# A perceiver layer on one core: the centre term of a graph convolution moved into the PSUM accumulation, with a reordered last convolution, an expert choice by ranks, and matrix products whose results nobody uses

**Trace summary.** The page is one execution under the profiler, slowest core; times in us unless marked ns, Lnnn a source line. Parts: engine busy times, 40 slices in busy tenths (PEclk is TensorE's granted clock), DMA queues, the critical chain, the costliest instruction groups (busy, mean ns, idle before and its releaser), DMA issues. The chain is left out here.

```text
span 338.0 us, 8454 instructions
## 1 busy us (share of the span) xinstructions
PE 238.5 (71%) x3499; PEld 139.2 (41%) x3499; DVE 242.8 (72%) x681; ACT 109.2 (32%) x207; POOL 73.7 (22%) x67
## 2 busy tenths in 40 slices
PE   2101778187678886976898978999987895199671
PEld 2100327133445443743445654755643621065440
DVE  5888996958837789576897669798898662547143
ACT  7300355334244453264543245424433000000100
POOL 6000860631124320124410124321010000100000
PEclk9999999789679997697998597999999555569977
DMA  6700000263007430004530058640610074000000
GB/s 190 281 0 0 0 1 4 25 70 32 3 11 79 46 41 2 4 2 43 57 32 3 2 202 248 65 46 2 222 82 2 3 197 106 0 0 2 0 2 16
DMA packets 74786, 17.92 MB, mean 53 GB/s; under 512 B 72774, under 2 KB 73094, under 8 KB 73980
## 3 DMA queue, kind: packets, MB, share of 16 engines
q1 hardware_dynamic: 74076, 13.77, 22.0%
q10 hardware_dynamic: 672, 3.60, 2.9%
HBM read 12.69 MB, written 0.13 MB: 38 GB/s over the span
## 5 line engine op out<-in xcount | busy, mean ns | idle before, releaser
L1470 PE MATMUL v_ps<-qc,wv 128*128 128x512 f16 (+2 forms) x216 | 56.0, 391 | 5.4 <-DVE vt L983 4.2
L983 DVE STREAM_TRANSPOSE vt<-v_ps 128x512 f32<-128x512 f32 (+2 forms) x72 | 44.2, 643 | 8.7 <-PE v_ps L1470 8.0
L1496 PEld LDWEIGHTS z_ps<-px,vt 128*32 128x32 f32 (+1 forms) x1376 | 33.4, 135 | 26.1 <-issue 24.8
L1496 PE MATMUL z_ps<-px,vt 128*32 128x30 f32 (+1 forms) x1376 | 38.8, 219 | 4.4 <-ACT gc L597 2.0
L499 POOL TENSOR_TENSOR md<-mx,cst 128x440 f32<-128x440 f32 (+1 forms) x16 | 19.1, 1197 | 92.2 <-DVE mx L996 92.2
L398 POOL TENSOR_TENSOR qc<-fs,f 128x1320 f16<-128x1320 f32 (+1 forms) x12 | 30.0, 2500 | 33.7 <-DVE qc L1012 27.0
L641 ACT ACTIVATE px<-pn,cst 128x440 f32<-128x440 f32 (+1 forms) x48 | 27.9, 649 | 22.0 <-DVE pn L1036 22.0
L1470 PEld LDWEIGHTS v_ps<-qc,wv 128*128 128x128 bf16 x216 | 18.7, 103 | 25.0 <-issue 6.6
L1434 PE MATMUL s_ps<-qc,qbd 128*128 128x30 f16 x688 | 19.8, 176 | 9.8 <-DVE qbd L1026 7.0
L1434 PEld LDWEIGHTS s_ps<-qc,qbd 128*128 128x128 f16 x688 | 19.1, 96 | 15.7 <-issue 15.2
L994 DVE SCALAR_TENSOR_TENSOR sc<-s_ps,cst,sc 128x440 f32<-128x440 f32 (+1 forms) x32 | 21.1, 660 | 4.6 <-ACT sc L615 3.7
(11 more groups left out here) (278 smaller groups left out, 392.5 us busy)
## 6 DMA issues: line engine op xcount, KB each, us to landing
qbd<-qc SPq DMA_DIRECT2D x36, 88.0 KB, 3.9
gate_sb<-in_gate SPq DMA_DIRECT2D x1, 2496.0 KB, 9.2
qbd<-in_up SPq DMA_DIRECT2D x1, 2496.0 KB, 9.2
oh<-in_fuse ACTq DMA_DIRECT2D x1, 1792.0 KB, 7.2
qbd<-qc SPq DMA_DIRECT2D x16, 80.0 KB, 3.3
oh<-in_moe ACTq DMA_DIRECT2D x1, 1024.0 KB, 9.7
vt<-in_ffn2a SPq DMA_DIRECT2D x1, 1024.0 KB, 5.0
vt<-in_ffn2a SPq DMA_DIRECT2D x1, 896.0 KB, 9.6
```

What stands on the lines that cost most here:

```text
L983: v.transpose(view(vt, 0, P, at, [[oc, n], [1, SLOT]]), v_ps[:, (c % 2) * 512:(c % 2) * 512 + n * SLOT]).then_inc(vt_ready, 1)
L1470: last = mm(v_ps[:, (c % 2) * 512:(c % 2) * 512 + n * SLOT], wv[:, w:w + P], qc[:, o:o + n * SLOT], start=part == 0, stop=part == 2)
L1496: last = mm(z_ps[p0:p0 + oc, o:o + PB * K], w, px[:, a:a + PB * K], start=True, stop=True)
```

**Starting point.**

| | us |
|---|---|
| median of 3 runs | 337.28 (336.12 to 341.42) |
| the profiled execution | 339.92 |
| its span, first to last instruction | 338.0 |
| PE busy | 238.5 (71%) |
| DVE busy | 242.8 (72%) |
| ACT busy | 109.2 (32%) |
| POOL busy | 73.7 (22%) |
| mean granted clock of PE | 0.861 |

**Task.**

```python
def _get_graph_features(feats, inds_list, perm, W_lin, b_lin, k=K):   # K = 10 neighbours
    center = feats[:, :, None, :]
    for inds in inds_list:                                            # four orders of the points
        neigh = gather(feats, inds)
        gf = concatenate([broadcast_to(center, (B, N, k, C)), neigh - center], axis=-1)
    ...
    attn = softmax(scores, axis=-1)                                   # per head of 32 channels
    out = einsum('bhij,bjhd->bihd', attn, qh)
    return out @ W_lin.T + b_lin
...
h1 = einsum('oc,bnkc->bonk', W_conv1, g1)          # 32 output channels
h1 = lrelu(instance_norm(h1, (2, 3)))
feats1 = h1.max(axis=-1)                           # over the 10 neighbours
h2 = ... the same on feats1 with W_conv2           # 64 output channels
f3 = concatenate([feats, feats1, feats2], axis=1)
return lrelu(instance_norm(einsum('oc,bcn->bon', W_conv3, f3)))
```

```python
# third part, after a layer norm; xf is 64 x 512
h = relu(layernorm32(xf @ gw1.T + gb1) * ln_gamma + ln_beta)
gates = h @ gw2.T + gb2                            # 8 experts
top_v, top_i = top_k(gates, 2); top_g = softmax(top_v)
allowed = counts_of_picks <= capacity
out = xf @ weight.T + (low-rank terms of the picked experts)
```

**Patch.**

- The centre term is added inside the accumulation. `attend` first issues three matmuls per run (three bf16 digits of the weights, `wcparts`) on the 16-bit features `f16x`, whose access pattern repeats each point ten times; then the weighted values accumulate on top. In layer 0 that is 12 matmuls of 330 columns (300 in a block's last piece) ahead of j = 0; in layer 1 6 matmuls ahead of each third, of 240, 240 and 180 columns (120 in the last piece). `centre`, `centre_part`, `gc` and the second copy `f16f` go.
- ACT adds the bias as it copies `z_ps` to `hs` (Identity with a bias in place of Copy).
- `piece_tail` drops the sum `hb`, and `tail` shrinks to one aggregation. `split_weights` has one more split.
- `conv3` parts 0 and 1 alternate between the batches; part 2 of batch 0 moves from ahead of the last `average` to behind it.
- PE issues 18 unused bf16 matmuls of 512 columns between `conv3` and the transposes of the first layer norm, and 9 between the feed-forward part and the transposes of the second.
- The experts: the 32 columns for `h` are a matmul group of their own (`moe_h`), the 128 low-rank columns follow (`lora_in`); the norm of `h` takes fewer instructions, and the two picks come from ranks counted on an 8 by 8 comparison: four instructions that wait for one another and four that do not, where before ten waited for one another and a copy followed. The difference of the two best gates, which ACT's exponential needs, is taken ahead of that instead of behind it.

```diff
@@ ACT @@
-                link(act.activation(f16h[:], r_ps[:, :], ACT.Copy))
-                act.activation(f16f[:, 0:N], f16h[:], ACT.Copy).then_inc(rep_used, 1)
+                act.activation(f16x[:, at:at + N], r_ps[:, :], ACT.Copy).then_inc(rep_used, 1)
...
-                act.wait_ge(centre_ready, lb + 1)
...
-                act.activation(gc[:, b * 2 * PTS:b * 2 * PTS + w], z_ps[:, 0:w], ACT.Copy).then_inc(gc_ready, 1)
...
-                               view(z_ps, 0, P, 0, [[Z_HALF, 2], [1, n]]), ACT.Copy).then_inc(hs_ready, 1)
+                               view(z_ps, 0, P, 0, [[Z_HALF, 2], [1, n]]), ACT.Identity,
+                               bias=bv_sb[:, 1:2]).then_inc(hs_ready, 1)
@@ DVE piece_tail, tail @@
-                for t, op in ((hm, ALU.max), (hb, ALU.add)):
-                    mark(v.tensor_reduce(view(t, 0, P, p0, [[PTS, 1 + l], [1, n]]),
-                                         view(hs, 0, P, at, [[PTS * K, 1 + l], [K, n], [1, K]]), AX, op))
+                mark(v.tensor_reduce(view(hm, 0, P, p0, [[PTS, 1 + l], [1, n]]),
+                                     view(hs, 0, P, at, [[PTS * K, 1 + l], [K, n], [1, K]]), AX, ALU.max))
...
-                link(v.scalar_tensor_tensor(hu[:, 0:w], hb[:, 0:w], 1.0 / K, centre, ALU.mult, ALU.add))
...
+                v.bn_aggr(mv[:, 0:2], bst[:, 0:6 * records]).then_inc(stat_in, 1)
+                dve.wait_ge(stat_in, 2 * lb + 1)
@@ PE attend @@
-                    pe.wait_ge(gc_ready, 1 + sum(t_ + (t_ == FEATURES_AT[0]) < at for t_ in FEATURES_AT))
...
+                    pe.wait_ge(rep_used, 2 * (g // PIECES + 1))
...
+                    pe.wait_ge(fs_ready, 2 * sorts)
...
+                for part in range(3) if l == 1 or j == 0 else ():
+                    w = wcparts[:, part * 96 + 32 * l:part * 96 + 32 * l + oc]
+                    for run in range(side):
+                        p0 = oc * run
+                        dst = z_ps[p0:p0 + oc, 0:groups * PB * K] if l == 0 else \
+                            view(z_ps, p0, oc, 0, [[Z_HALF, 2], [1, groups * PB * K]])
+                        mm(dst, w, view(f16x, 0, P, first + run * PTS, [[2 * PTS, 1 + l], [1, groups * PB], [0, K]]),
+                           start=part == 0, stop=False)
...
-                    last = mm(z_ps[p0:p0 + oc, o:o + PB * K], w, px[:, a:a + PB * K], start=True, stop=True)
+                    last = mm(z_ps[p0:p0 + oc, o:o + PB * K], w, px[:, a:a + PB * K], start=False,
+                              stop=run >= RUNS - side and
+                              group == (0 if l == 0 else 4 * j) + groups - 1)
@@ PE, end @@
-                    conv3(0, [0, 1, 2])
-                    conv3(1, [0, 1])
+                    for j in range(2):
+                        for b in range(B):
+                            conv3(b, [j])
+            conv3(0, [2])
             conv3(1, [2]).then_inc(h3_ready, 1)
+            def idle_products(n):
+
+                for i in range(n):
+                    mm(banks[6], rhs2[:, 0:P], rhs2[:, :], start=True, stop=True)
+
+            pe.wait_ge(log_ready, STEPS)
+            idle_products(18)
             pe.wait_ge(xn_ready, 1)
...
             down(1).then_inc(y_ready, 1)
+            idle_products(9)
             pe.wait_ge(xn2_ready, 1)
...
-                last = mm(banks[0][0:T, 0:E * R + 32], xnT[:, k, :], moe1_sb[:, k * moe1_w:(k + 1) * moe1_w],
+                last = mm(banks[3][0:T, 0:32], xnT[:, k, :], moe1_sb[:, k * moe1_w + E * R:(k + 1) * moe1_w],
                           start=k == 0, stop=k == NK - 1)
             last.then_inc(moe_h, 1)
+            for k in range(NK):
+                last = mm(banks[0][0:T, 0:E * R], xnT[:, k, :], moe1_sb[:, k * moe1_w:k * moe1_w + E * R],
+                          start=k == 0, stop=k == NK - 1)
+            last.then_inc(lora_in, 1)
@@ DVE, experts @@
-            for k in range(2):
-                link(v.tensor_scalar(eq, gt, top[:, k:k + 1], None, ALU.is_equal))
-                if k == 1:
-                    link(v.tensor_tensor(eq, eq, free, ALU.mult))
-                link(v.tensor_tensor(pk, eq, rev, ALU.mult))
...
-            v.tensor_copy(mo[:, 110:126], one).then_inc(picks_ready, 1)
-            v.tensor_tensor(mo[:, 199:200], top[:, 1:2], top[:, 0:1], ALU.subtract).then_inc(top_exp_in, 1)
+            v.tensor_tensor(mo[:, 199:200], top[:, 1:2], top[:, 0:1], ALU.subtract).then_inc(top_exp_in, 1)
...
+            link(v.tensor_tensor(gap, view(mo, 0, T, 32, [[0, E], [1, E]]), view(mo, 0, T, 32, [[1, E], [0, E]]),
+                                 ALU.subtract))
...
+            link(v.scalar_tensor_tensor(win, gap, 0.0, win, ALU.is_gt, ALU.add))
+            link(v.tensor_reduce(mo[:, 48:56], win, AX, ALU.add))
```

More of the change, by code:

```diff
@@ L260, in perceiver_layer @@
         rst = sb("rst", [T, 16])
+        below = sb("below", [T, E * E])
         s_ps = ctx.enter_context(nc.psum_tensor("s_ps", [P, 3 * 512], F32))
@@ L652, in evacuate @@
                         n = GROUPS[r] * PB * K
-                        act.activation(hs[:, lb * PTS * K + at:lb * PTS * K + at + n], z_ps[:, 0:n], ACT.Copy)\
+                        act.activation(hs[:, lb * PTS * K + at:lb * PTS * K + at + n], z_ps[:, 0:n], ACT.Identity,
+                                       bias=bv_sb[:, 0:1])\
                            .then_inc(hs_ready, 1)
@@ L963, in split_weights @@
             def split_weights():
-                link(split([wparts[:, i * 96:(i + 1) * 96] for i in range(3)],
-                           [frest[:, i * P:i * P + 96] for i in range(2)], wnb[:]))
+                for parts, src in ((wcparts, wc_sb), (wparts, wnb)):
+                    link(split([parts[:, i * 96:(i + 1) * 96] for i in range(3)],
+                               [frest[:, i * P:i * P + 96] for i in range(2)], src[:]))
                 for half in range(3):
@@ L1228, in _ @@
             v.tensor_scalar(h3, x1, rst[:, 12:13], rst[:, 13:14], ALU.subtract, ALU.mult).then_inc(xn_ready, 1)
+            mark(v.tensor_tensor(below[:, :].rearrange("p (a b) -> p a b", a=E),
+                                 view(rowc_sb, 0, T, 96 + E, [[0, E], [1, E]]),
+                                 view(rowc_sb, 0, T, 96 + E, [[1, E], [0, E]]), ALU.is_gt))
             dve.wait_ge(gp_ready, 1)
@@ L1408, in sort_features @@
                 last.then_inc(sorted_ready, 1)
-            def centre(lb):
-                l = lb // B
-                if lb == 1:
-                    pe.wait_ge(hs_ready, chunks_before(pieces_up_to(FEATURES_AT[0] - 2)))
-                pe.wait_ge(rep_used, 2 * (lb + 1))
-                pe.wait_ge(fs_ready, 2 * (lb + 1))
-                oc = OUT_CH[l]
-                side = P // oc
-                for q in range(PIECES):
-                    p0, o = oc * (q % side), (q // side) * PTS
-                    last = mm(z_ps[p0:p0 + oc, o:o + PTS], wn_sb[:, l, 0:oc], f16f[:, q * PTS:(q + 1) * PTS],
-                              start=True, stop=True)
-                last.then_inc(centre_ready, 1)
             def scores(g):
@@ L1483, in attend @@
                     pe.wait_ge(vt_ready, value_chunks(g + 1))
-                    pe.wait_ge(gc_ready, 1 + sum(t_ + (t_ == FEATURES_AT[0]) < at for t_ in FEATURES_AT))
-                    if at - 1 == FEATURES_AT[0]:
-                        pe.wait_ge(fs_ready, 4)
+                    pe.wait_ge(rep_used, 2 * (g // PIECES + 1))
+                    sorts = 1 + sum(t_ + (t_ == FEATURES_AT[0]) < at or t_ == FEATURES_AT[0] == at - 1
+                                    for t_ in FEATURES_AT)
+                    pe.wait_ge(fs_ready, 2 * sorts)
                 if i >= 1:
@@ L1489, in attend @@
                 t0, n = third(g, j)
+                b, r = g // PIECES % B, g % PIECES
+                groups = GROUPS[r] if l == 0 else n // RUNS
+                first = b * PIECES * PTS + (r * GROUPS[0] + (0 if l == 0 else 4 * j)) * PB
+                for part in range(3) if l == 1 or j == 0 else ():
[6 more added lines that the diff above has]
+                           start=part == 0, stop=False)
                 for t in range(t0, t0 + n):
@@ L1511, in average @@
                 pe.wait_ge(stat_in, 2 * lb + r + 1)
-                mm(mt_ps[:, 440:441], const(f"mean{lb // B}"), mv[:, 2:3], start=True, stop=True)\
+                mm(mt_ps[:, 440:441], const(f"mean{lb // B}"), mv[:, 2 * r:2 * r + 1], start=True, stop=True)\
                     .then_inc(stat_mean, 1)
@@ L1529, in _ @@
             later_differences(1)
-            centre(0)
             pe.wait_ge(wv_ready, 12)
@@ L1599, in _ @@
                     gather(feats)
-                if urgent:
-                    centre(feats)
-                elif t - 1 == FEATURES_AT[0]:
-                    centre(1)
                 if tail == 2 * B - 1:
```

85 lines of the change are left out of this document (28 added, 57 removed).

**Forecast.** PE was taken as the bound in layer 1, nearly level with DVE in layer 0, with one chain from 272 us on. The terms summed to -9.8 us, taken off the 337.28 us median: 327.5 us, range 318.5 to 335.

**After the run.** Faster: a run takes 4.1% less time than it did.

The kernel after takes 322.85 us (median of 4 runs) beside 337.03 us of the kernel before on the same chip: a ratio of 0.9586, with a 95% interval of 0.9558 to 0.9613. The forecast was 327.5 us; rival 1, in which the clock doesn't fall at 261 us, gave 321.3. The profiled execution of after took 322.9 us, its span is 320.3 us, its mean granted clock 0.921. The two spans lie 17.7 us apart and the medians 14.2, because executions of before differ (of 13 in a later series six took 334.8 to 337.1 us and seven 338.4 to 339.6) and its profiled one, with 339.92 us, is among the longer.

The account below looks back on a forecast made before the run.

Parts of the forecast that it names:

- rival 1: Clock does not fall at 261 us after PE's idle gap in step 17; 321.3 us, chance 28%.
- rival 3: Unused products neither raise the clock before the feed-forward part nor hold it to the experts; 334.9 us, chance 12%.
- Rival 2: Centre matmuls of different column groups do not overlap; +14.3 us, 341.8 us, chance 7%.
- Rival 4: Weight loads of the column groups stand alone, not hidden under matmuls; 5 us, 332.5 us, chance 5%.
- Steps 3 to 10 without 7: Attention steps where added centre matmuls count against DVE's dropped second reduction and PE's waits; +0.8 us.
- Step 7: End of block 0: DVE's shorter statistics let PE start the average earlier, and DVE takes the mean up sooner; -2.5 us.
- Steps 11 to 16: Attention steps taken as PE bound, so the extra centre matmuls count, less some gaps; +2.9 us.
- Step 17: DVE bound: two sums of 0.82 us go, extra matmuls fit PE's 2.47 us gap; -1.6 us.
- Step 18: Thirds and ACT's copies follow one another with PE at 1.2 GHz, so centre matmuls add +2.1 us.
- Convolution: Last convolution: alternating passes overlap, so `average` starts 5.0 us earlier, and one DVE wait (0.2) goes; -5.2 us.
- Feed-forward part: PE's work from 294.31 to 302.4 us then runs at 2.4 GHz; -3.8 us.
- experts: Nine products hold the clock, matmuls for `h` shrink (-1.5), picks (-0.95) and exponential (-0.35) come sooner; sum -2.8 us.

Follow-up runs that it names:

- full_width: The kernel after with each centre matmul given 128 columns of weights into all 128 partitions instead of one column group; 335.79 us, ratio 0.9949.
- rest_only: The kernel before with the alternating convolution, unused products and expert part of after, old centre term left in; 330.07 us, ratio 0.9805.
- second_sum: The kernel after with DVE's second reduction per piece put back, its result unread; 325.23 us, ratio 0.9656.
- gap_filled: The kernel before with eight unused products in PE's 2.47 us idle gap of step 17; 335.65 us, ratio 0.9972.
- queue_and_clock: The kernel after with relu's transpose and gate logits earlier in PE's expert queue, and 23, 4 and 13 unused products; 320.31 us, ratio 0.9498.
- queue_split: `queue_and_clock` with the identity ahead of relu's transpose and three main products ahead of the counts instead of two; 319.51 us, ratio 0.9462.

**Why the prediction was right, and where it was not.**

The sign and the range held; the forecast case was not the one that came. Rival 1 came for the steps and the convolution, and a part of rival 3 for the end. Of the three signs that the prediction named for being wrong, the third came: the clock at the end did not hold.

- **The price of the centre matmuls: right, a little high.** 0.43 us a piece (predicted 0.48), 0.33 and 0.26 a third (0.37 and 0.30). Rival 2 came to nothing, and `full_width` shows that it was sized well: +12.9 us (11.0 of them in the steps of its trace) where it said +14.3. Rival 4 came to nothing too: three passes of 330 columns at 2.4 GHz are 0.41 us, so twelve loads add 0.02 us. The Trainium skill ("TensorE: Matmul & The Clock Gate", "The mechanism") has loads overlap with matmuls in flight only in another row group; these 0.02 us speak against it.
- **Steps 3 to 10 without 7 (+0.8), measured -2.4.** Of this -2.1 is step 3, whose beginning lay at 1.2 GHz in before and not in after; of the eight traces with the whole change in the steps three have step 3 at 6.8 us and the others at 8.3 to 8.9. That is the clock, not the edit. The rest is -0.3 where +0.8 was forecast.
- **Step 7 (-2.5): right.** -3.12 with step 8, -2.0 against the trace of `rest_only`.
- **Steps 11 to 16 (+2.9), measured +0.4: mis-sized.** Steps 13, 14 and 15 cost 0.06, 0.57 and 0.55 where 0.5, 0.75 and 1.04 were forecast: the price was lower, `attend` behind the centre matmuls takes 1.07 us instead of 1.12, and in step 15 the row sum starts 0.2 us sooner after the projection ahead of it. Step 16 became 0.86 shorter where 0 was forecast; `second_sum` keeps that, so it is not the second sum that pays here; in the timelines the first average comes 1.2 us sooner after the row maximum, with one aggregation ahead of it. No run has the centre matmuls with the long statistics, so for the steps this is read from the traces and not tested. The +0.10 of steps 11 and 12 says little, since their length moves with the clock.
- **Step 17 (-1.6): right,** -1.76; `second_sum` gives 1.5 back.
- **Step 18 (+2.1), measured -1.14: the step that failed.** The forecast took the clock of before, 1.2 GHz from 261 us on, as given; in after it stayed at 2.4 GHz to 265.9 us, and rival 1 had -1.05. Beside step 18 of `rest_only`, which is at 2.4 GHz too (3.82 us), after's 4.70 is 0.9 longer: the price of the three thirds. The traces bear out that the clock goes with the gap: with 2.47, 2.46 and 2.00 us of idle PE (before, `rest_only`, `second_sum`) it fell there, in the other eleven, with 0.62 us (`gap_filled`) to 1.26, it held until the convolution. That the fall by itself is worth 3 us they do not: `gap_filled` gained nothing that can be told.
- **Convolution (-5.2, with rival 1 -6.4): right,** -6.18, and DVE's aggregation now sets the average. It is not the order's alone: undoing it costs 4.3 us, and without the short statistics 2.8 us of it turn into a wait for DVE (`rest_only`). (Rival 1 sets its -6.4 against -5.0, where the sum has -5.2; with that it comes to 321.5 us.)
- **18 products (+0.3): nothing,** they end 1.26 us early.
- **Feed-forward part (-3.8), measured -1.82, and experts (-2.8), measured -1.68: mis-sized, as the clock did not hold.** Both terms took it as held once it was back. It fell again at 283.0 and 306.9 us, after stretches with idle PE: 1.26 us ahead of the first transposes and 0.47 us behind them for ACT's copy, and 0.89 and 0.52 us on both sides of the second transposes. Where it held, the terms came as forecast. For the feed-forward part it held in `queue_and_clock` and `queue_split`, where more products filled the first two of these waits (20.9 us, 3.3 less than before), and in one of the eight traces with 18 products, `second_sum` (20.70 us). For the experts it held, with the code of after, in five traces (13.84 to 13.86 us, 2.7 less than before) that have the same 0.9 and 0.5 us of idle PE; so what made it fall there in after stays open. Within the experts, `h` took 1.4 us less (-1.5 forecast), but the queue behind it, 2.55 us at 2.4 GHz by the forecast, took 4.0, mostly at 1.2 GHz. The picks gave 0.90 (0.95).
- **Bias in ACT's copies (0 to 0.05 us on a copy): 0.09 us.** 240 columns take 0.461 us with the bias and took 0.372. The Trainium skill ("ScalarE: Activation LUTs", "What ACT_TABLE_LOAD costs") has about 93 ns for such a pointer operand; the traces agree, with 89. Only in step 18 does PE wait for these copies, twice (0.61 and 0.56 us, before 0.52 and 0.47).
- **From the profile to the median.** The forecast took 9.8 us, worked out on the profiled execution of before, off the median of its runs. The steps of that execution took 3.4 us longer than those of `rest_only`, with the same code; so much of the 17.7 us between the spans is not the edit's.

The misses partly cancel: the steps and the convolution gave 10.7 us more than forecast in these two traces, feed-forward part and experts 3.1 less. That the median of after lies no further than 4.7 us from the forecast is in part luck.

**What to carry to other kernels.**

A term such as "from here on at full clock" needs its own check for every later stretch in which the engine idles: name the wait, and what fills it. An edit that shortens DVE's work where PE is the bound pays at other places, here at the ends of blocks and in step 17, where PE waits for DVE, so cost it there. A span from one execution should be set beside spans of other kernels with the same code in a stage, as the clock alone moved a stage by 1 to 3 us.

**What the runs showed of the hardware that was not expected.**

- Matmuls in different column groups overlap whatever their order of issue. Twelve of 330 columns, three digits of a group one behind the other in the program, took 0.43 us to the next `attend`, as when alternating, and in the trace they start in three rounds of four, at 105.69, 105.84 and 105.98 us; if each had started only when the one ahead of it in its group was through, in program order, the last would have started 8 x 330 columns (1.10 us) after the first. The Trainium skill ("TensorE: Matmul & The Clock Gate", "The mechanism") has matmuls in strict program order in start and end; this run speaks against it for column groups.
- A moving operand that repeats each element ten times with step 0 costs nothing extra here: 3 x 330 columns in 0.43 us at 2.4 GHz are about one cycle a column.
- Filling an idle gap of PE with 1.7 us of unused products kept the clock up in the trace (`gap_filled`), and bought nothing that could be measured: behind it PE still waited 0.62 and 1.40 us for DVE.
